# Embedding lookup by one-hot matmuls: one pick a step becomes a gather in steps 1 to 5, all tables are split, and ScalarE makes a quarter of step 0's one-hots

## The edit

In steps 1 to 5 the first of the ten tables is gathered instead of picked: each tile has 18 gathers and 18 transposes there, and each step nine picks. All ten tables are split before their pick of step 0, so none is picked in float32. In step 0 ScalarE makes two of the eight one-hots of tables 2 to 9, as |id - row| and then ReLU(1 - distance); VectorE makes the other six, and makes five one-hots of the second table ahead of the first low half. A loaded table goes to stage n mod 6. The ids of step 0 are loaded first and those of the later steps behind the first two tables.

```diff
-GATHERED = [f for f in range(FEATURES) if f not in PICKED]
-SLOTS = GATHERED + PICKED
+
+GATHERED_TOO = range(1, 6)
+GATHERED = [f for f in range(FEATURES) if f not in PICKED] + PICKED[:1]
+SLOTS = GATHERED + PICKED[1:]
 NG = len(GATHERED)
+
+
+def gathers(tile):
+    return NG if tile // TILES in GATHERED_TOO else NG - 1
+
+
+def picks_of(s):
+    return range(1 if s in GATHERED_TOO else 0, NP)
...
-STAGE = [0, 1, 2, 3, 4, 5, 0, 3, 4, 5]
-
-WHOLE = range(7, NP)
+
+HELPED = range(2, NP)
+HELPED_CHUNKS = range(6, PICK_CHUNKS)
...
+def turn_width(tile, i):
+
+    return min(TURN_WIDTH, gathers(tile) - TURN_WIDTH * i)
...
-    p = [("pick", s, n) for n in range(NP)]
+    p = [("pick", s, n) for n in picks_of(s)]
...
+PICKS = [(s, n) for s in range(STEPS) for n in picks_of(s)]
+PICK_PLACE = {pick: g for g, pick in enumerate(PICKS)}
+
+
+def helped(g, c):
+    return g in HELPED and c in HELPED_CHUNKS
+
+
+def helped_until(g, c):
+
+    whole = min(max(g - HELPED[0], 0), len(HELPED)) * len(HELPED_CHUNKS)
+    return whole + (max(c + 1 - HELPED_CHUNKS[0], 0) if g in HELPED else 0)
...
+        distance = x1_half[0][:, 0:len(HELPED_CHUNKS), :]
...
+        def wait_chunk_free(queue, w):
+
+            if w >= ONEHOT_RING:
+                before, used = divmod(w - ONEHOT_RING, PICK_CHUNKS)
+                if used < PICK_CHUNKS - 1:
+                    queue.wait_ge(chunk_used, before * (PICK_CHUNKS - 1) + used + 1)
+                else:
+                    queue.wait_ge(shared_full, PLACE[("pick",) + PICKS[before]] + 1)
...
+                if tile == TILES:
+                    pool.wait_ge(later_gids_loaded, 16)
+                for g, f in enumerate(SLOTS[:gathers(tile)]):
...
-            sp.dma_start(gids[:, :, :], gather_ids[:, :, :]).then_inc(gids_loaded, 16)
+                    sp.dma_start(staged[n % STAGES][p0:p1, :, :], rows_of[p0:p1, :, :]
+                                 ).then_inc(table_loaded[n % STAGES], 16)
+
+            sp.dma_start(gids[:, 0, :], gather_ids[:, 0, :]).then_inc(gids_loaded, 16)
             for n in range(STAGES):
                 load_table(n)
+                if n == 1:
+                    sp.dma_start(gids[:, 1:, :], gather_ids[:, 1:, :]).then_inc(later_gids_loaded, 16)
             for n in range(STAGES, NP):
 
-                sp.wait_ge(low_ready, STAGE[n] + 1)
+                sp.wait_ge(low_ready, n - STAGES + 1)
...
+            def help_onehots(n):
+
+                ids, loaded, value = pids_of(n)
+                act.wait_ge(loaded, value)
+                for k, c in enumerate(HELPED_CHUNKS):
+                    done = (n - HELPED[0]) * len(HELPED_CHUNKS)
+                    if done > 0:
+                        act.wait_ge(helped_ready, done)
+                    nc.scalar.activation(distance[0:PICK_PART, k, :], ids[0:PICK_PART, :], ACT.Abs,
+                                         bias=minus_row[0:PICK_PART, c:c + 1]).then_inc(distance_ready, 1)
+                for k, c in enumerate(HELPED_CHUNKS):
+                    w = n * PICK_CHUNKS + c
+                    wait_chunk_free(act, w)
+                    act.wait_ge(distance_ready, (n - HELPED[0]) * len(HELPED_CHUNKS) + k + 1)
+                    nc.scalar.activation(onehot[0:PICK_PART, w % ONEHOT_RING, :], distance[0:PICK_PART, k, :].bitcast(fp32),
+                                         ACT.Relu, scale=-1.0, bias=1.0).then_inc(helped_ready, 1)
...
                         if item[0] == "pick" and s == 0 and item[2] + 2 < NP:
                             high_half(item[2] + 2)
+                            help_onehots(item[2] + 2)
...
-                if unit > 0:
+                if unit == 0:
+
+                    dve.wait_ge(helped_ready, helped_until(NP - 1, PICK_CHUNKS - 1))
...
-            def make_onehots(s, n):
-                g = s * NP + n
+            def make_onehots(s, n, chunks=range(PICK_CHUNKS)):
+                g = PICK_PLACE[s, n]
                 ids, loaded, value = pids_of(g)
                 dve.wait_ge(loaded, value)
-                for c in range(PICK_CHUNKS):
+                for c in chunks:
+                    if helped(g, c):
+                        continue
                     w = g * PICK_CHUNKS + c
-                    if w >= ONEHOT_RING:
-
-                        before, used = divmod(w - ONEHOT_RING, PICK_CHUNKS)
-                        if used < PICK_CHUNKS - 1:
-                            dve.wait_ge(chunk_used, before * (PICK_CHUNKS - 1) + used + 1)
-                        else:
-                            dve.wait_ge(shared_full, PLACE[("pick",) + divmod(before, NP)] + 1)
+                    wait_chunk_free(dve, w)
...
                 if s == 0:
+                    ahead = ONEHOT_RING - PICK_CHUNKS
                     make_onehots(0, 0)
+                    make_onehots(0, 1, range(ahead))
                     low_half(0)
                     low_half(1)
                     for n in range(1, NP):
-                        make_onehots(0, n)
-                        if n + 1 not in WHOLE and n + 1 < NP:
+                        make_onehots(0, n, range(ahead if n == 1 else 0, PICK_CHUNKS))
+                        if n + 1 < NP:
                             low_half(n + 1)
-                    for n in WHOLE:
-                        low_half(n)
                     split_w1()
                     continue
-                for n in range(NP):
+                for n in picks_of(s):
...
             def pick(s, n, dst):
-                g = s * NP + n
-                whole = s == 0 and n in WHOLE
-                if whole:
-                    pe.wait_ge(table_loaded[STAGE[n]], 16 * len(PARTS) * (n // STAGES + 1))
-                elif s == 0:
+                g = PICK_PLACE[s, n]
+                if s == 0:
                     pe.wait_ge(low_ready, n + 1)
-                elif s == 1 and n == 0:
-                    pe.wait_ge(low_ready, NP)
                 for c in range(PICK_CHUNKS):
-                    pe.wait_ge(onehot_ready, g * PICK_CHUNKS + c + 1)
-                    if whole:
-                        last = nc.tensor.matmul(dst, staged[STAGE[n]][0:PICK_PART, c, :],
-                                                onehot[0:PICK_PART, (g * PICK_CHUNKS + c) % ONEHOT_RING, :].bitcast(fp32),
-                                                start=(c == 0), stop=(c == PICK_CHUNKS - 1))
-                    for half in range(0 if whole else HALVES):
+                    if helped(g, c):
+                        pe.wait_ge(helped_ready, helped_until(g, c))
+                    else:
+                        pe.wait_ge(onehot_ready, g * PICK_CHUNKS + c + 1 - helped_until(g, c))
+                    for half in range(HALVES):
                         last = nc.tensor.matmul(dst, halves[0:PICK_PART, n, c, half, :],
```

More of the change, by code:

```diff
@@ L83 @@
 ROW_SLOTS = 8
-def turn_width(i):
-    return min(TURN_WIDTH, NG - TURN_WIDTH * i)
+def turn_width(tile, i):
+    return min(TURN_WIDTH, gathers(tile) - TURN_WIDTH * i)
 def turns(tile):
@@ L185, in build @@
         row_id = sb("row_id", [128, PICK_CHUNKS], fp32)
+        minus_row = sb("minus_row", [128, PICK_CHUNKS], fp32)
         table_size = PICK_CHUNKS * DIM
@@ L205, in build @@
         gids_loaded = sem("gids_loaded")
+        later_gids_loaded = sem("later_gids_loaded")
         pids_loaded = [sem(f"pids_loaded{n}") for n in range(PIDS_RING)]
@@ L226, in build @@
         onehot_ready = sem("onehot_ready")
+        distance_ready = sem("distance_ready")
+        helped_ready = sem("helped_ready")
         chunk_used = sem("chunk_used")
@@ L291, in _ @@
                 s, t = divmod(tile, TILES)
-                for g, f in enumerate(GATHERED):
+                if tile == TILES:
+                    pool.wait_ge(later_gids_loaded, 16)
+                for g, f in enumerate(SLOTS[:gathers(tile)]):
                     i, j = divmod(g, TURN_WIDTH)
@@ L315, in load_table @@
                 for p0, p1 in PARTS:
-                    sp.dma_start(staged[STAGE[n]][p0:p1, :, :], rows_of[p0:p1, :, :]
-                                 ).then_inc(table_loaded[STAGE[n]], 16)
-            sp.dma_start(gids[:, :, :], gather_ids[:, :, :]).then_inc(gids_loaded, 16)
+                    sp.dma_start(staged[n % STAGES][p0:p1, :, :], rows_of[p0:p1, :, :]
+                                 ).then_inc(table_loaded[n % STAGES], 16)
+            sp.dma_start(gids[:, 0, :], gather_ids[:, 0, :]).then_inc(gids_loaded, 16)
             for n in range(STAGES):
                 load_table(n)
+                if n == 1:
+                    sp.dma_start(gids[:, 1:, :], gather_ids[:, 1:, :]).then_inc(later_gids_loaded, 16)
             for n in range(STAGES, NP):
-                sp.wait_ge(low_ready, STAGE[n] + 1)
+                sp.wait_ge(low_ready, n - STAGES + 1)
                 load_table(n)
@@ L374, in load_pids @@
             def load_pids(g):
-                s, n = divmod(g, NP)
+                s, n = PICKS[g]
```

(23 more changed lines are left out.)

## What the kernel has to compute

```python
e = stack([tbl_f[ids[:, f]] for f in range(27)], axis=1)      # 2048 x 27 x 128
pairs = einsum('bfd,bgd->bfg', e, e)[lower triangle]          # 351 numbers a sample
x = concatenate([bottom, pairs, bottom], axis=1)              # 2048 x 607
h = relu(x @ W1 + b1); h = relu(h @ W2 + b2); y = h @ W3      # 512, 256, 1
```

## The kernel as it stood

| What | Value |
| --- | --- |
| time, median of 3 | 403.54 us |
| time of the profiled execution | 403.08 us |
| its span | 401.2 us |
| TensorE busy | 377.5 us (94%) |
| TensorE busy from 0 to 60 us | 42.0 of 60 us |
| TensorE busy from 100 to 350 us | 249.1 of 250 us |
| VectorE busy, ScalarE busy | 242.2 us, 159.8 us |
| VectorE, one low half | 1244 ns |
| ScalarE, one high half | 1048 ns |
| ScalarE, one ReLU of 128x256 with bias | 474 ns |
| DMA share from 0 to 20 and from 20 to 40 us | 0.90 and 0.98 |

### One profiled run, no edit

How to read it: one execution, slowest core, us unless ns; L and a number is a source line. 1 busy time by engine, 2 the same in 40 slices (tenths; PEclk the granted TensorE clock), 3 DMA queues, 4 the chain that set the end, 5 groups by cost and what they waited for, 6 DMA issues and landing times.

```text
span 401.2 us, 8175 instructions
## 1 busy us (share of the span) xinstructions
PE 377.5 (94%) x3104; PEld 363.1 (91%) x3104; DVE 242.2 (60%) x747; ACT 159.8 (40%) x291; POOL 265.7 (66%) x283
## 2 busy tenths in 40 slices
PE   0877989999999999999999999999999999999986
PEld 0866889999999999999999999999999999999975
DVE  3899838980489407990389605992189705992120
ACT  2343254335432444335442354225343354334522
POOL 4777777777777777777777777777776777530020
PEclk9998999999999999999999999999999999999999
DMA  7999375643356442653445442653436533430220
GB/s 188 246 235 211 98 180 141 156 111 103 72 133 129 85 122 65 157 112 91 98 113 134 101 113 62 149 124 79 117 88 146 108 102 72 117 79 0 71 58 0
DMA packets 50331, 45.80 MB, mean 114 GB/s; under 512 B 30443, under 2 KB 42368, under 8 KB 50292
## 3 DMA queue, kind: packets, MB, share of 16 engines
q0 software_dynamic: 8832, 18.09, 19.5%
q1 hardware_dynamic: 28980, 16.17, 16.2%
q10 hardware_dynamic: 12480, 11.02, 12.0%
HBM read 39.27 MB, written 5.98 MB: 113 GB/s over the span
## 4 chain that ended last, share of the span: by engine, by line
PE 89%; POOL 4%; DMA 3%; issue 2%; ACT 1%; DVE 0%
PE shared L605 35%; PE prods L688 24%; PE shared L617 10%; PE shared L639 7%; PE turned L672 7%; POOL rows L298 4%; PE shared L601 3%; DMA rows<-in_tbl,gids 2%; PE prods L617 1%; DMA gids<-in_gather_ids 1%; PE shared L661 1%; ACT products L432 0%; ACT features L420 0%; DVE hid L533 0%; ACT hid L410 0%
## 5 line engine op out<-in xcount | busy, mean ns | idle before, releaser
L298 POOL DMA_INDIRECT rows<-in_tbl,gids x272 | 262.4, 965 | 91.2 <-issue 80.4
L549 DVE TENSOR_SCALAR onehot<-pids,row_id 125x256 fp32r<-125x256 int32 x592 | 183.2, 385 | 16.5 <-PE shared L605 11.9
L605 PE MATMUL shared<-onehot,halves 125*128 125x256 f32 x1232 | 163.8, 291 | 13.8 <-DVE halves L476 10.5
L605 PEld LDWEIGHTS shared<-onehot,halves 125*128 125x128 f32 x1232 | 155.1, 194 | 17.9 <-issue 11.1
L688 PEld LDWEIGHTS prods<-features 128*108 128x108 f32 x1024 | 100.2, 175 | 5.0 <-issue 2.9
L688 PE MATMUL prods<-features 128*108 128x108 f32 x1024 | 101.8, 258 | 2.1 <-ACT features L420 1.1
L399 ACT COPY features<-shared 128x256 f32<-128x256 f32 x80 | 29.8, 373 | 125.4 <-PE shared L605 114.6
L432 ACT COPY products<-prods 108x864 f32<-108x864 f32 x64 | 56.2, 879 | 51.6 <-PE prods L688 51.0
L529 DVE TENSOR_SCALAR hid<-hid,w_sb 128x256 f32<-128x256 f32 x8 | 2.9, 364 | 100.7 <-ACT hid L410 100.7
L617 PE MATMUL shared<-x_half,w_half 128*128 128x256 f32 (+1 forms) x336 | 45.3, 287 | 0.0
L672 PE MATMUL turned<-ident,rows 128*128 128x128 f32 x272 | 39.1, 273 | 2.9 <-DMA rows<-in_tbl,gids 2.6
(11 more groups left out here) (28 smaller groups left out, 83.6 us busy)
## 6 DMA issues: line engine op xcount, KB each, us to landing
pids<-in_pick_ids ACTq DMA_DIRECT2D x74, 128.0 KB, 3.4
scratch<-products SPq DMA_DIRECT2D x62, 91.1 KB
products<-in_tbl SPq DMA_DIRECT2D x10, 448.0 KB
rows<-in_tbl,gids POOLq DMA_INDIRECT x272
x<-scratch SPq DMA_DIRECT2D x47, 52.0 KB
x<-in_bottom_t SPq DMA_DIRECT2D x8, 128.0 KB, 3.1
x<-scratch SPq DMA_DIRECT2D x47, 6.5 KB
hid<-in_w_pairs SPq DMA_DIRECT2D x3, 234.0 KB
```

Of the source, the lines that this page charges most:

```text
L298: pool.indirect_dma_start(rows[:, q % ROW_SLOTS, j * DIM:(j + 1) * DIM], None, tables[f][:, :], bass.IndirectOffsetOnAxis(ap=gids[:, s, t ...
L549: nc.vector.tensor_scalar(onehot[0:PICK_PART, w % ONEHOT_RING, :], ids[0:PICK_PART, :], row_id[0:PICK_PART, c:c + 1], None, ALU.is_equal). ...
L605: last = nc.tensor.matmul(dst, halves[0:PICK_PART, n, c, half, :], onehot[0:PICK_PART, (g * PICK_CHUNKS + c) % ONEHOT_RING, :], start=(hal ...
```

## Expected

From about 60 us on, TensorE, working without a gap, was taken to set the time: 403.5 - 9.2 (steps 1 to 5) - 4.3 (step 0) + 1 (new waits) = 391.0 us, range 386 to 397.

## Measured

Faster: a run takes 1.2% less time than it did.

The kernel takes 398.16 us after the change (median of 6 runs, 396.71 to 399.0), against 402.47 us before (6 runs): the ratio is 0.9879, with a 95% interval of 0.9843 to 0.9915. It is about 1.2% faster, one third of what was forecast, and lies outside the forecast range.

What follows compares the result with a forecast made beforehand.

Steps and rivals of the forecast that it cites:

- A step loses one pick and gains two transposes: Steps 1 to 5, TensorE: 2.13 us less for 16 matmuls, two transposes more; 1.84 us a step, 9.2 us in all.
- GpSimd, with two gathers more a step, was to keep ahead of TensorE, but barely: Steps 1 to 5: 36 gathers take 45 us against TensorE's 46; 1 us of new waits allowed, most likely in step 1.
- Step 0 was to be 4.3 us shorter: Step 0: split picks, fewer VectorE one-hots and a smaller ids load, with ScalarE's small operations in the way, save 4.3 us.
- The three picks that had been float32: Step 0, TensorE: three float32 picks of 11.1 us take 6.4 us once split, 4.7 us less.
- VectorE's last one-hot: Step 0: 16 one-hots fewer (6.1 us), three low halves more (3.7 us), so it comes about 2.5 us earlier.
- The cap: Step 0: last of 34 gathers out near 47.5 us, landed near 51, capping the gain at 6 to 7 us.
- the smaller load of ids: Step 0: spares about 1 us of the load's 4.77 us, and with it every gather of step 0.
- The way to be slower: Step 0, ScalarE: 16 table reloads of 1283 ns, 20.5 us, giving near 414 us; chance of slower 0.06.

## Looking back

### Why the prediction was wrong

It forecast 391.0 us (386 to 397), 12.5 us less; the spans differ by 4.3 us. The direction was right. Of the 8.2 us that are missing, 3.6 us are missing in steps 1 to 5, 3.2 us in step 0 and 1.4 us behind step 5. The main cause of the small gain: in steps 1 to 5 GpSimd, which issues the gathers one behind another at 1.25 us each, became the engine that sets the pace. With the two added gathers of each step not issued and all of TensorE's work kept, the kernel took 391.05 us instead of 398.16 us; with two more gathers a step instead it took 413.26 us, a step growing from 45.2 to 47.8 us. That 391.05 us is the forecast figure is chance: there steps 1 to 5 gave 12.6 us, where 9.2 us were counted for TensorE's work, and step 0 gave nothing, where 4.3 us were.

- **A step loses one pick and gains two transposes, 1.84 us on TensorE.** Right in kind, and too small: where nothing holds TensorE up, its step fell from 46.1 to 43.6 us, 2.5 us. By the chain's times (5.76 us for 48 matmuls, 0.44 us for four transposes) the instructions are 1.7 us of it. The other 0.8 us fits a wait for VectorE's one-hots in the last two picks, which is gone with eight one-hots fewer a step; no run changed it alone. These are two pairs of picks from one step of the kernel before, the seventh and eighth and then the last two, in the chain of waits (start us, us, what):

```profile
124.59 3.84 PE shared L605 x32
...
128.53 4.54 PE shared L605 x32
```

- **GpSimd, with two gathers more a step, was to keep ahead of TensorE, but barely, with 1 us of new waits.** This is the step that failed. GpSimd's side was sized rightly, 45 us for 36 gathers (45.2 us measured). TensorE's was not: its step was taken as the time after step 0 divided by seven, 48 us, and 46 us with the change. But the last step, with the layers of two units in it, takes 59.9 us; the middle ones took 46.1 us before and need 43.6 us now. So GpSimd is the slower one by 1.6 us a step. TensorE waited 7.1 us for rows in steps 1 to 5, some 1.4 us in each and not in the first alone (none in them with the added gathers not issued), and they gave 4.6 us instead of the 8.2 us that were counted, waits included.

- **Step 0 was to be 4.3 us shorter, by split picks, fewer one-hots on VectorE and a smaller load of ids.** It gave 1.1 us, and alone, with no table moved to the gathers, the kernel took 402.52 us against 402.86 us, no measurable gain. The last pick was done 3 us earlier. The three picks that had been float32 took 8.3 us instead of 11.2 us by the times of their copies, 2.9 us less and not the 4.7 us counted; ahead of them nothing was won, as TensorE stood 5.3 us for the rows of the fourth turn. VectorE's last one-hot came 1.3 us later (45.1 instead of 43.8 us) and not 2.5 us earlier. The cap was mis-sized too: the last rows of the second tile were to land near 51 us. The last turn was transposed at 57.1 us, hardly earlier than before, since the gathers of step 0 took 1064 ns (1019 before) instead of the 965 reckoned with, the smaller load of ids took 4.42 us instead of 4.77 (0.35 us won, not 1), and the last full turn's rows landed 6.7 us after the start of their last gather (with the later layers' weights loaded later and two picks moved ahead, the last row of all landed 2.5 us after the start of its own). But even a better step 0 would have brought nothing: with its waits relieved, step 1 began 2.5 us earlier and the kernel took 399.05 us.

- **Behind step 5 no change was counted.** It took 1.4 us more. 1.0 us of that is in the last step, where the last two picks took 4.80 us instead of 3.83. This is that step, before and after (window us, length; PE, PEld, DVE, ACT, POOL busy (x instructions); granted clock, DMA share, GB/s):

```profile
341.28:401.20 59.92, 55.28 (x455) 52.81 (x453) 26.33 (x93) 22.41 (x43) 11.39 (x12) 1.00 0.22 54
...
335.96:396.90 60.94, 56.26 (x454) 53.31 (x453) 28.19 (x93) 22.43 (x43) 23.30 (x26) 1.00 0.28 68
```

GpSimd, which was further ahead before, has 26 instructions in it instead of 12, and VectorE's 93 instructions take 1.9 us more. In the kernel before, VectorE made 22 one-hots in the 5.5 us after the last gather (355.2 to 360.7 us); in the kernel after it made 20 in 6.0 us while gathers went on (351 to 357 us). So the picks seem to have waited for one-hots that are slower beside gathers; no run changed that alone.

- **The way to be slower: the distance |id - row| makes ScalarE reload its function table for each helped table, near 414 us.** It did not come. In the first 70 us of the kernel after there is one load, as before, and the new operations are short. (The Trainium skill, "ScalarE: Activation LUTs", section "Table sets: the hidden batching unit", says that abs and ReLU are in every set of tables; the trace agrees.) The columns are line, engine, operation, out<-in, count | busy us, mean ns | idle before:

```profile
L447 ACT ACTIVATE onehot<-x_half 125x256 fp32r<-125x256 f32 x16 | 5.8, 407 | 5.1 <-PE shared L660 5.1
...
L441 ACT ACTIVATE x_half<-x,minus_row 125x256 fp32r<-125x256 int32 x8 | 3.7, 514 | 0.0
...
L430 ACT ACT_TABLE_LOAD x1 | 1.3, 1283 | 2.6 <-issue 2.6
```

### What to carry to other kernels

When work moves from the pacing engine to another that is nearly as busy, compare the two in one repeating step, read from that step's own start and end: an average over all steps, with the long last one in it, hid that the second engine would become the slower. Count an engine that issues transfers by the whole interval from one issue to the next, its 0.3 us between instructions included, and not by its busy share: it was 66% before the change, on an engine whose gathers waited only 6.4 us for TensorE. And once such an issuer paces the steps, a gain ahead of them is waited away, as was here an earlier start of step 1 by 2.5 us.

### What the runs showed of the hardware

**Gathers that start while VectorE makes a low half are longer.** In the kernel after, some of VectorE's low halves in step 0 (start us, us, ...):

```profile
23.57 1.21 DVE L538 TENSOR_TENSOR halves<-products,halves 125x1024 fp32r<-125x1024 f32 x1
...
26.81 1.23 DVE L538 TENSOR_TENSOR halves<-products,halves 125x1024 fp32r<-125x1024 f32 x1 [0.32 <-ACT halves L430]
...
39.29 1.23 DVE L538 TENSOR_TENSOR halves<-products,halves 125x1024 fp32r<-125x1024 f32 x1 [4.09 <-ACT halves L430]
...
42.16 1.21 DVE L538 TENSOR_TENSOR halves<-products,halves 125x1024 fp32r<-125x1024 f32 x1
```

and GpSimd's gathers:

```profile
23.05 0.95 POOL L339 DMA_INDIRECT rows<-in_tbl,gids  x1 [0.31 <-issue]
...
27.14 1.71 POOL L339 DMA_INDIRECT rows<-in_tbl,gids  x1 [0.30 <-issue]
...
39.49 1.84 POOL L339 DMA_INDIRECT rows<-in_tbl,gids  x1 [0.30 <-issue]
...
42.89 1.30 POOL L339 DMA_INDIRECT rows<-in_tbl,gids  x1 [0.31 <-issue]
```

Each long gather starts inside a low half, and ends 0.8 us behind it: 27.14 + 1.71 is 28.85, and the half ended at 28.04 (26.81 + 1.23); likewise 41.33 and 40.52, and 44.19 and 43.37. It is as if it had begun just ahead of the half's end. A gather that was under way when a half began is not longer (at 23.05, the half at 23.57). A low half reads two operands in SBUF, and a gather reads its ids there. (The Trainium skill, "SBUF — State Buffer", section "Who interferes with whom", says that a VectorE instruction with two inputs in SBUF contends with a GpSimd instruction that reads SBUF, and that the one issued first goes through; these traces agree in time.) No run here separates it from other causes. The low halves moved in line with the picks, and the gathers of step 0 went from 1019 to 1064 ns.

**TensorE's clock after a wait.** In the kernel after, TensorE idled from 28 to 33 us for rows. From 33 to 36 us the granted clock was 0.50, the level of 1.2 GHz, and from 36 to 40 us 0.69; the two picks at 34.02 us took 6.05 us, where two picks take 4.08 us at a granted clock of 1.00 in steps 1 to 5. So some 2 us more were lost behind a wait of 5.3 us. In the kernel before, where this wait was 2.58 us, the clock was 0.59 from 36 to 40 us; of the three float32 picks the first two, which began there, took 7.63 us, and the third, at a clock of 1.00, took 3.47 us. With two more picks ahead of this turn TensorE did not wait for its rows, the clock stayed at 1.00 from 28 to 40 us, and a pick took 2.1 to 2.4 us in the timeline.
